# A decoder layer on one core: the o-product ahead of the weighted values, the Gram product on two output halves, and the reciprocal behind a quantising half

## The chip, the core and the metric

The kernel runs on one core of a Trainium2 chip. A core has TensorE (matmuls, which read SBUF and write PSUM), VectorE (DVE), ScalarE (ACT) and GpSimd (POOL) for element-wise work, and SyncE (SP), from which most transfers are issued. Each engine works through its own queue in order; engines wait for each other on semaphores. The metric is the device time of the program in microseconds (us); lower is better.

## The reference, cut to what matters

```python
x = layernorm(x + attn(x))         # 32 heads, 8 key/value heads, 4-bit weights with scales, rope, causal softmax
x = layernorm(x + xattn(x, ctx))   # linear attention, 8 heads of 64; softmax of q over features, of k over tokens
x = layernorm(x + ffn(x))          # ternary weights: sign(w) * (|w| > 0.7 * mean|w|), silu(gate) * up, down

# attn, per key/value head g with its 4 query heads
scores = q @ k.T / sqrt(128); probs = softmax(scores + causal)
out   += (probs @ v) @ Wo[g]
# xattn, per sequence and head h
context = softmax_tokens(k_h).T @ v_h          # v = ctx @ Wv, out = (q_h @ context) @ Wo
```

x and ctx are 16 sequences of 64 tokens of 512 numbers, so 1024 rows, worked as 8 tiles of 128 rows (two sequences each). All is computed to float32 exactness by splitting an operand into a high and a low float16 part.

## The kernel before

`prepare_block` turns the 4-bit weights into scaled float16 pairs. On the side it folds the cross-attention's Wv and Wo into one table `u` of 64 x 512: TensorE multiplies them per head into `u_ps` (line 148), VectorE copies them out.

`attention_block` runs 8 tiles x 8 steps, a step g being one key/value head with its four query heads. It is software pipelined over steps n: every engine has its function `step(i, g, n, phase)`, and the order of the statements in it is the order of its queue. TensorE in step n does: the projections `pj` of q and k (line 508, 60 matmuls of 128 columns) and `v_ps` (line 515, 12), the transposes `tr` of the probabilities of step n-2 (522), the scores of step n-1 (530, 12 matmuls of 64 columns), the weighted values `pv` of step n-2 (539, float32, 64 rows each, 4 records in the profile), and the o-product `oacc` of step n-3 (550, 12 matmuls of 512 columns). `pv` waits for `probs_t`, which ScalarE copies out of `tr` (712). The o-product waits for `c_lo` of step n-3, and at the first head of a tile for `residual`, since `oacc` must have been read.

ScalarE in step n, in this order: `qk_hi` of n-1 (708), `probs_t` (712), `c_hi`, the float16 copy of `pv` (716), `v_rows` (722), in the last step of a tile `xt_hi`, the high part of the next tile's columns of x (702), then four exponentials `probs` with their row sums (730).

VectorE in step n: rope products `by_cos` and `by_sin` (625, 628) from `pj`; masked scores `probs` (635) and their maximum `neg_max` (642); `c_lo` = `pv` - `c_hi` (647); in the last step of a tile `xt_lo` (609), for which the next tile's projections wait; the reciprocal `rcp` of the row sums (657); then, by phase, work for the ternary weights around `qk_lo` (616), for which the scores of the next TensorE step wait. In tiles 0 to 2 (phase "sum") that is one sum of absolute values before `qk_lo` and one after it (661), in tile 3 the thresholds, in steps 0 to 5 of tiles 4 to 7 (phase "quantise") half 0 of a chunk before `qk_lo` and half 1 after it, each of two operations, `below` (598) and `q_out` (603). In step g = 2 it adds the residual of the tile before into `z` (679, shown as keep_x_out), in steps 6 and 7 it normalises it. GpSimd adds the rope products into `rot` (742) and multiplies `probs` by `rcp` (748); the transposes `tr` of the next step wait for that. SyncE loads the chunks `ffn_in` (449) when their half buffers are free, stores `q_out` (467), and in one step of each tile also loads the next columns and residual rows (434, 441).

`cross_block` runs 8 tiles x 8 slots in the same manner (a slot is one 128-column part of one of the tile's two sequences). TensorE in a slot does: logits `kl` and `ql` (904, 910), the Gram product `gm` of slot n-2 (923: four float32 matmuls with 64 weight columns over 128 moving columns, accumulated over the four quarters j of the features; 8 records), transposes `trk` (932) and `trp` (939); in slots 2 and 6 `nb` = Gram times `u` (949), in slot 3 `ob`, the attention output (893: float32, 64 weight columns over 512 moving columns, the two sequences on PSUM partitions 0 to 63 and 64 to 127 in turn; 16 records). VectorE scales `nb` into `m_sb` (1016). `ffn_block` follows and is not touched.

## Time and profile before

| | us |
|---|---|
| median of 3 runs (range) | 1146.69 (1145.76 to 1148.56) |
| the profiled execution, its own time | 1146.67 |
| its span, first to last instruction | 1144.9 |
| preparation, up to the first projection | 118.8 |
| attention, up to the first cross-attention logits | 571.1 |
| cross-attention, up to the first transposes of the feed-forward part | 275.5 |
| feed-forward part | 179.5 |
| TensorE / VectorE / ScalarE / GpSimd busy | 997.5 / 811.4 / 500.2 / 353.3 |

The rows read from the trace stand further below. In a row of a timeline the first number is the start in us, the second the duration, then come engine, line, operation, output<-inputs, shape and how many instructions the row merges; a bracket at the end gives how long the engine had been idle and who released it. The duration of a matmul includes its latency, so what a matmul costs in a stream is the distance between starts.

### The profile page before, as it was taken

What the parts mean: (1) busy time and instruction counts of PE and PEld (TensorE: products, weight loads), DVE (VectorE), ACT (ScalarE), POOL (GpSimd) and SP (SyncE); (2) the same over time, 40 slices, a digit from 0 to 9 for tenths busy, and PEclk for the clock granted to TensorE, in tenths of its full rate; (3) what the DMA queues carried; (4) which work ended last, traced back from release to release, by engine and by line L of the source; (5) the groups of instructions that cost most, each with busy time, mean ns of one, the idle gap of its engine ahead of it and who ended that gap; (6) DMA issues with size and microseconds to landing.
All of it is one profiled execution on the core that took longest, in us unless ns stands there. A gap on an engine that the chain in (4) does not pass through costs nothing. (4 is left out here: it accounts for less than half of the span.)

```text
span 1144.9 us, 25062 instructions
## 1 busy us (share of the span) xinstructions
PE 997.5 (87%) x9098; PEld 655.9 (57%) x9104; DVE 811.4 (71%) x1443; ACT 500.2 (44%) x1274; POOL 353.3 (31%) x298
## 2 busy tenths in 40 slices
PE   3253699999989899999999978999999996999997
PEld 1010677777666677666767745666666663444443
DVE  7686587878747588887888857788898873443434
ACT  2254234343423343334333327777788762430330
POOL 2498222222212232222222224444555441000000
PEclk9999999999999999999999998999999997999999
DMA  9581122222111022231222303121111110000000
GB/s 305 187 316 61 57 93 65 86 73 83 57 52 52 25 86 83 73 111 37 87 78 85 103 29 89 56 66 60 64 28 40 64 43 10 1 1 28 10 1 37
DMA packets 43637, 82.41 MB, mean 72 GB/s; under 512 B 5712, under 2 KB 14288, under 8 KB 43568
## 3 DMA queue, kind: packets, MB, share of 16 engines
q1 hardware_dynamic: 41904, 80.22, 21.1%
q10 hardware_dynamic: 1664, 1.28, 0.4%
q8 instruction: 42, 0.69, 0.3%
q14 instruction: 27, 0.22, 0.1%
HBM read 70.99 MB, written 10.49 MB: 71 GB/s over the span
## 5 line engine op out<-in xcount | busy, mean ns | idle before, releaser
L508 PE MATMUL pj<-keep_xt_hi,keep_weights 128*128 128x128 f16 x2560 | 224.5, 221 | 28.9 <-PEq L70 16.9
L508 PEld LDWEIGHTS pj<-keep_xt_hi,keep_weights 128*128 128x128 f16 x2560 | 200.6, 99 | 46.3 <-issue 26.3
L508 PE MATMUL pj<-keep_xt_lo,keep_weights 128*128 128x128 f16 x1280 | 220.6, 221 | 0.0
L742 POOL TENSOR_TENSOR rot<-by_cos,by_sin 128x640 f32<-128x640 f32 x64 | 98.6, 1541 | 316.1 <-DVE by_sin L628 302.4
L550 PE MATMUL oacc<-keep_weights,c_hi 128*128 128x512 f16 x512 | 156.3, 388 | 1.6 <-DVE keep_x_out L679 1.6
L508 PEld LDWEIGHTS pj<-keep_xt_lo,keep_weights 128*128 128x128 f16 x1280 | 126.3, 99 | 0.0
L730 ACT ACTIVATE probs<-probs,neg_max 128x64 f32<-128x64 f32 x256 | 85.8, 336 | 83.6 <-DVE neg_max L642 83.5
L628 DVE TENSOR_TENSOR by_sin<-pj,keep_sin 64x640 f32<-64x640 f32 x128 | 105.2, 822 | 1.7
L712 ACT ACTIVATE probs_t<-tr 128x256 f32<-128x256 f32 x64 | 24.5, 383 | 178.9 <-PE tr L522 178.9
L1141 POOL TENSOR_TENSOR p_q<-p_q,q_rcp 128x512 f32<-128x512 f32 x64 | 66.8, 1044 | 105.5 <-DVE q_rcp L988 101.9
L550 PE MATMUL oacc<-keep_weights,c_lo 128*128 128x512 f16 x256 | 98.5, 385 | 0.0
L138 PE MATMUL scale_ps<-parts,pick 128*128 128x512 bf16 (+1 forms) x96 | 39.5, 554 | 60.6 <-DVE w L179 41.9
L550 PEld LDWEIGHTS oacc<-keep_weights,c_hi 128*128 128x128 f16 x512 | 45.6, 99 | 70.8 <-issue 26.7
L309 POOL TENSOR_TENSOR keep_weights<-w,keep_weights 128x1280 f32 (+1 forms) x24 | 70.8, 2975 | 23.4 <-ACT keep_weights L291 13.1
L625 DVE TENSOR_TENSOR by_cos<-pj,keep_cos 128x640 f32<-128x640 f32 x64 | 52.5, 821 | 34.3 <-PE pj L508 34.1
L616 DVE TENSOR_TENSOR qk_lo<-rot,qk_hi 128x640 f16<-128x640 f32 x64 | 54.2, 847 | 24.2 <-ACT qk_hi L708 24.2
L923 PE MATMUL gm<-e_t,c_t 128*64 128x128 f32 x512 | 69.5, 279 | 0.9 <-ACT e_t L1095 0.4
L923 PEld LDWEIGHTS gm<-e_t,c_t 128*64 128x64 f32 x512 | 54.2, 136 | 27.8 <-issue 25.3
L1083 ACT ACTIVATE e_k<-kl,k_bias,keep_xfac 128x512 f32<-128x512 f32 x64 | 49.9, 780 | 36.4 <-DVE k_bias L992 31.3
L984 DVE TENSOR_REDUCE k_neg<-kl 128x1 f32<-128x512 f32 x64 | 44.0, 687 | 29.7 <-PE kl L904 28.8
L716 ACT ACTIVATE c_hi<-pv 128x512 f16<-128x512 f32 x64 | 38.2, 597 | 61.0 <-PE pv L539 61.0
L748 POOL TENSOR_TENSOR probs<-probs,rcp 128x256 f32<-128x256 f32 x64 | 41.5, 649 | 72.0 <-DVE rcp L657 72.0
(180 smaller groups left out, 2276.1 us busy)
## 6 DMA issues: line engine op xcount, KB each, us to landing
ffn_in<-in_ffn_w SPq DMA_DIRECT2D x96, 256.0 KB, 3.0
keep_weights<-in_w_int SPq DMA_DIRECT2D x32, 640.0 KB, 5.7
ternary_scratch<-q_out SPq DMA_DIRECT2D x48, 128.0 KB, 1.7
keep_ffn_q<-ternary_scratch SPq DMA_DIRECT2D x24, 256.0 KB, 4.1
x_res<-in_x_rows SPq DMA_DIRECT2D x8, 256.0 KB, 3.5
x_scratch<-keep_x_out SPq DMA_DIRECT2D x8, 256.0 KB, 2.0
ffn_in<-in_c_rows SPq DMA_DIRECT2D x8, 256.0 KB, 2.8
keep_x_raw<-x_scratch SPq DMA_DIRECT2D x8, 256.0 KB, 3.7
```

Source lines behind the costliest of these rows:

```text
L309: nc.gpsimd.tensor_tensor(weights[:, g, k, 1, :], w32[:, k, :], weights[:, g, k, 0, :], ALU.subtract).then_inc(lo_pool, 1)
L508: last = nc.tensor.matmul(pj[:, cols], w[:, g, k, cols], xs[:, k * P:(k + 1) * P], start=(k == 0 and part == 0), stop=(k == KT - 1 and par ...
L550: last = nc.tensor.matmul(oacc[:], cs[:, (g - 3) % 2, cols], w[:, go, h, PC:WC], start=(go == 0 and h == 0 and part == 0), stop=(go == GRO ...
L616: nc.vector.tensor_tensor(qk_lo[:], rot[:], qk_hi[:], ALU.subtract).then_inc(qk_split, 1)
L625: nc.vector.tensor_tensor(by_cos[:].rearrange("p (h t) -> p h t", h=heads), src, cos[:, None, :].to_broadcast([P, heads, P]), ALU.mult)
L628: last = nc.vector.tensor_tensor(out[a:a + HALF], src[b:b + HALF], sin[b:b + HALF, None, :].to_broadcast([HALF, heads, P]), ALU.mult)
L730: last = nc.scalar.activation(probs[:, cols], probs[:, cols], ACT.Exp, bias=neg_max[:, h:h + 1], accum_out=psum_row[:, h:h + 1])
L742: nc.gpsimd.tensor_tensor(rot[:].rearrange("p (b h q) -> p h b q", b=2, h=GH + 1), by_cos[:].rearrange("p (h b q) -> p h b q", h=GH + 1, b=2),
L923: last = nc.tensor.matmul(gm[:, tk * P:(tk + 1) * P], c_t[:, bk, j * XD:(j + 1) * XD], e_t[:, bk, j, tk * P:(tk + 1) * P], start=(j == 0), ...
L984: nc.vector.tensor_reduce(k_neg[:], kl[:], AX.X, ALU.max, negate=True).then_inc(m["k_maxed"], 1)
L1083: nc.scalar.activation(e_k[:, s % 2, :], kl[:], ACT.Exp, bias=k_bias[:], scale=k_scale, accum_out=z_k[:, b, t:t + 1]).then_inc(m["k_exped" ...
L1141: nc.gpsimd.tensor_tensor(p3, p3, q_rcp[:, :, None].to_broadcast([P, XH, XD]), ALU.mult).then_inc(m["q_normed"], 1)
```

## The change

It does three things. In TensorE's step the o-product (of step n-3) is issued ahead of the weighted values (of step n-2) and no longer behind them. In VectorE's step the reciprocal moves down past two branches: in the "sum" phase (tiles 0 to 2) it then stands behind both sums and behind `qk_lo`, in the quantising steps behind half 0 and ahead of `qk_lo`, and in the remaining steps directly behind `c_lo` as before. In the cross-attention the four matmuls of the Gram product go to two halves of PSUM's partitions, quarters 0 and 1 to the lower, 2 and 3 to the upper, in the order 0, 2, 1, 3; the sum of the halves is left to the product with `u`, which now contracts over 128 rows, `u` standing in both halves (`u_ps`, `keep_u`, `g_t` and `gm` grow from 64 to 128 partitions).

```diff
@@ prepare_block
-        u_ps = ctx.enter_context(nc.psum_tensor("u_ps", [XD, XH * XD], F32))
+        u_ps = ctx.enter_context(nc.psum_tensor("u_ps", [P, XH * XD], F32))
...
-                last = nc.tensor.matmul(u_ps[:, cols], wv[:, cols], wo[:, cols], start=True, stop=True)
+                for half in range(2):
+                    last = nc.tensor.matmul(u_ps[half * XD:(half + 1) * XD, cols], wv[:, cols], wo[0:XD, cols],
+                                            start=True, stop=True)
@@ attention_block, TensorE's step, behind the scores
-                if live(n, 2, STEPS):
-                    pe.wait_ge(pt_copied, n - 1)
-                    reached(pe, c_lo_done, n - 2)
-                    ...                                   # pv
-                    last.then_inc(weighed, 1)
                 if live(n, 3, STEPS):
                     ...                                   # oacc
                     last.then_inc(o_done, 1)
+                if live(n, 2, STEPS):
+                    pe.wait_ge(pt_copied, n - 1)
+                    reached(pe, c_lo_done, n - 2)
+                    ...                                   # pv
+                    last.then_inc(weighed, 1)
@@ attention_block, VectorE's step
-                if live(n, 1, STEPS):
-                    dve.wait_ge(exped, n)
-                    reached(dve, normed, n - 1)
-                    nc.vector.reciprocal(rcp[:], psum_row[:]).then_inc(inverted, 1)
                 if phase == "sum":
                     ...
                 if quantising:
                     quantise(g // ROW_TILES, quant_unit(i, g), 0)
+                if live(n, 1, STEPS):
+                    dve.wait_ge(exped, n)
+                    reached(dve, normed, n - 1)
+                    nc.vector.reciprocal(rcp[:], psum_row[:]).then_inc(inverted, 1)
                 if live(n, 0, STEPS) and phase != "sum":
                     qk_low(n)
@@ cross_block, TensorE's slot
-                    for j in range(NT):
-                        last = nc.tensor.matmul(gm[:, tk * P:(tk + 1) * P], c_t[:, bk, j * XD:(j + 1) * XD],
-                                                e_t[:, bk, j, tk * P:(tk + 1) * P],
-                                                start=(j == 0), stop=(j == NT - 1))
+                    for r in range(NT // 2):
+                        for half in range(2):
+                            j = half * (NT // 2) + r
+                            last = nc.tensor.matmul(gm[half * XD:(half + 1) * XD, tk * P:(tk + 1) * P],
+                                                    c_t[:, bk, j * XD:(j + 1) * XD],
+                                                    e_t[:, bk, j, tk * P:(tk + 1) * P],
+                                                    start=(r == 0), stop=(r == NT // 2 - 1))
```

## Rows read from the trace of the kernel before

**Rows 1.** Timeline, one step of tile 1, TensorE: start, duration, operation, idle before.

```profile
229.48 0.28 PE L508 MATMUL pj<-keep_xt_hi,keep_weights 128*128 128x128 f16 x2
...
233.50 0.39 PE L522 MATMUL tr<-keep_ident,probs 128*128 128x128 f32 x2
...
234.05 0.19 PE L530 MATMUL scores_ps<-qk_hi,qk_lo 128*128 128x64 f16 x1
234.37 0.70 PE L539 MATMUL pv<-probs_t,v_rows 64*128 64x256 f32 x4
235.00 0.61 PE L550 MATMUL oacc<-keep_weights,c_hi 128*128 128x512 f16 x2
...
237.60 0.28 PE L508 MATMUL pj<-keep_xt_hi,keep_weights 128*128 128x128 f16 x2
```

**Rows 2.** The same stretch, VectorE.

```profile
229.88 0.18 DVE L657 RECIPROCAL rcp<-psum_row 128x4 f32<-128x4 f32 x1 [0.90 <-ACT probs L730]
...
230.71 0.82 DVE L616 TENSOR_TENSOR qk_lo<-rot,qk_hi 128x640 f16<-128x640 f32 x1
231.44 0.68 DVE L661 TENSOR_REDUCE abs_sums<-ffn_in 128x512 f32 x1
```

**Rows 3.** The same stretch, ScalarE.

```profile
235.12 0.60 ACT L716 ACTIVATE c_hi<-pv 128x512 f16<-128x512 f32 x1 [0.80 <-PE pv L539]
...
236.54 0.35 ACT L730 ACTIVATE probs<-probs,neg_max 128x64 f32<-128x64 f32 x1 [0.66 <-DVE neg_max L642]
...
237.88 0.72 ACT L708 ACTIVATE qk_hi<-rot 128x640 f16<-128x640 f32 x1
```

**Rows 4.** The same stretch, GpSimd.

```profile
230.14 0.61 POOL L748 TENSOR_TENSOR probs<-probs,rcp 128x256 f32<-128x256 f32 x1 [1.11 <-DVE rcp L657]
```

**Rows 5.** Timeline, TensorE, the first projections of tiles 1 to 6.

```profile
180.69 0.28 PE L508 MATMUL pj<-keep_xt_hi,keep_weights 128*128 128x128 f16 x2
...
246.12 0.28 PE L508 MATMUL pj<-keep_xt_hi,keep_weights 128*128 128x128 f16 x2 [0.24 <-DVE keep_xt_lo L609]
...
313.58 0.39 PE L508 MATMUL pj<-keep_xt_hi,keep_weights 128*128 128x128 f16 x2 [2.28 <-issue]
...
395.31 0.28 PE L508 MATMUL pj<-keep_xt_hi,keep_weights 128*128 128x128 f16 x2
...
462.37 0.28 PE L508 MATMUL pj<-keep_xt_hi,keep_weights 128*128 128x128 f16 x2 [1.38 <-DVE keep_xt_lo L609]
...
532.37 0.28 PE L508 MATMUL pj<-keep_xt_hi,keep_weights 128*128 128x128 f16 x2 [1.47 <-DVE keep_xt_lo L609]
```

**Rows 6.** Timeline, the last step of tile 1, ScalarE and VectorE.

```profile
243.23 0.60 ACT L716 ACTIVATE c_hi<-pv 128x512 f16<-128x512 f32 x1 [0.80 <-PE pv L539]
...
243.88 0.72 ACT L702 ACTIVATE keep_xt_hi<-keep_xt,keep_fac 128x512 f16<-128x512 f32 x1
...
245.24 0.74 DVE L609 SCALAR_TENSOR_TENSOR keep_xt_lo<-keep_xt,keep_fac,keep_xt_hi 128x512 f16<-128x512 f32 x1
```

**Rows 7.** Stretches: PE, PEld, DVE, ACT, POOL busy, then the granted clock, DMA.

```profile
314.00:317.00 3.00, 3.00 (x32) 3.00 (x31) 0.35 (x1) 0.00 (x0) 0.00 (x0) 0.53 0.46 167
```

**Rows 8.** Timeline, tile 5: TensorE's wait for the residual, VectorE's for a chunk.

```profile
493.33 0.59 PE L550 MATMUL oacc<-keep_weights,c_hi 128*128 128x512 f16 x2 [0.78 <-DVE keep_x_out L679]
...
507.93 0.49 DVE L598 TENSOR_SCALAR below<-ffn_in,thr 128x512 bf16<-128x512 f32 x1 [0.88 <-DMA ffn_in<-in_ffn_w]
...
509.22 0.82 DVE L616 TENSOR_TENSOR qk_lo<-rot,qk_hi 128x640 f16<-128x640 f32 x1
```

**Rows 9.** Timeline, cross-attention, a slot 3 on TensorE, and VectorE's wait before it.

```profile
919.32 0.86 DVE L1016 TENSOR_TENSOR m_sb<-nb,r_k 64x256 f32<-64x256 f32 x2 [0.62 <-PE nb L949]
...
919.87 0.38 PE L910 MATMUL ql<-keep_wqk_lo,xs 128*128 128x512 f16 x1
920.18 1.09 PE L923 MATMUL gm<-e_t,c_t 128*64 128x128 f32 x8
...
922.22 3.65 PE L893 MATMUL ob<-p_t,m_sb 128*64 128x512 f32 x16
```

More of the change, by code:

```diff
@@ L281, in _ @@
             act.dma_start(wv[:], ins["wv"]).then_inc(small_in, 16)
-            act.dma_start(wo[:], ins["wo"]).then_inc(small_in, 16)
+            act.dma_start(wo[0:XD, :], ins["wo"]).then_inc(small_in, 16)
             act.dma_start(keep["half_of"][:], ins["half_of"]).then_inc(small_in, 16)
@@ L532, in step @@
                     last.then_inc(scored, 1)
-                if live(n, 2, STEPS):
-                    pe.wait_ge(pt_copied, n - 1)
-                    reached(pe, c_lo_done, n - 2)
-                    gv = (g - 2) % NV
-                    for b in range(2):
-                        rows = slice(b * S, (b + 1) * S)
-                        last = nc.tensor.matmul(pv[:, b, 0:GH * S], v_rows[rows, gv, :], probs_t[rows, :],
-                                                start=True, stop=True)
-                    last.then_inc(weighed, 1)
                 if live(n, 3, STEPS):
@@ L553, in step @@
                     last.then_inc(o_done, 1)
+                if live(n, 2, STEPS):
+                    pe.wait_ge(pt_copied, n - 1)
+                    reached(pe, c_lo_done, n - 2)
+                    gv = (g - 2) % NV
+                    for b in range(2):
+                        rows = slice(b * S, (b + 1) * S)
+                        last = nc.tensor.matmul(pv[:, b, 0:GH * S], v_rows[rows, gv, :], probs_t[rows, :],
+                                                start=True, stop=True)
+                    last.then_inc(weighed, 1)
             schedule(pe, step, [(1, TILES - 1)])
@@ L796, in cross_block @@
         q_rcp = sb("q_rcp", [P, XH], F32)
-        g_t = sb("g_t", [XD, XH * XD], F32)
+        g_t = sb("g_t", [P, XH * XD], F32)
         m_sb = sb("m_sb", [P, 2, NT, XD], F32)
@@ L815, in cross_block @@
         trp = ps("trp", [P, D], F32)
-        gm = ps("gm", [XD, D], F32)
+        gm = ps("gm", [P, D], F32)
         ob = ps("ob", [P, D], F32)
@@ L1373, in decoder_layer @@
         hold(whole, "wqk_lo", [P, 2, XH * XD], F16)
-        hold(whole, "u", [XD, XH * XD], F32)
+        hold(whole, "u", [P, XH * XD], F32)
         hold(whole, "bo", [P, 1], F32)
```

## Prediction, made before the change was run

> **What bounds the kernel now.** I read the engines' shares on the page first: TensorE is busy in 997.5 of 1144.9 us. So each part is judged by what TensorE waits for. In the attention the timeline of one step shows it [rows 1]: 8.12 us from the first projection to the next one (229.48 to 237.60), in one unbroken stream but for one place. The last score starts at 234.05 and costs 0.03 in the stream; the weighted values start at 234.37. That gap of 0.29 us is the wait for `probs_t`. Behind it pv takes 0.63 and the o-product 2.60 us up to the next projection. VectorE and ScalarE each have slack in such a step: 0.90 us ahead of the reciprocal, 0.66 ahead of the exponentials [rows 2, 3]. The starts of the tiles [rows 5] show where it is otherwise: a "sum" tile takes 65.43 us (tile 1), a quantising tile 67.06 (tile 4) or 70.00 (tile 5), because there VectorE comes late with `qk_lo`, the residual [rows 8] and `xt_lo` (1.47 us of idle TensorE). In the cross-attention TensorE again runs without a gap [rows 9].
>
> **The order of pv and the o-product, a plain step.** The o-product now fills the gap. Scores end 4.60 us into the step, the o-product takes 2.60, pv 0.63. Going from 128-row matmuls to a form of another shape has a price of its own: from `ql` to `gm` it is 0.31 us where a matmul of 512 columns in a stream costs 0.22 (2.60/12), so 0.09. The step becomes 4.60 + 2.60 + 0.09 + 0.63 = 7.92 us: 0.20 saved, bounds 0 and 0.29.
>
> But `pv` comes 2.4 us later, and everything queued behind it does. ScalarE's `c_hi` starts 0.75 after pv's start (234.37 to 235.12); it waits in ScalarE's queue ahead of `v_rows`, of `xt_hi` and of the exponentials. I count from pv's start. The next operation but one can start 0.65 after `c_hi` [rows 6], at 1.40. The exponentials take 1.34 up to `qk_hi` [rows 3], 2.74; `qk_hi` with its signal 0.76, 3.50. There `qk_lo` can start.
>
> **The "sum" tiles (0 to 2), where both moves meet.** Here the reciprocal now stands behind `qk_lo` and the second sum. `qk_lo` starts at 3.50, the second sum 0.73 later [rows 2] at 4.23, the reciprocal 0.60 later at 4.83, GpSimd's normalising 0.26 after that (229.88 to 230.14, [rows 2, 4]), and it ends at 5.70; with the signal 5.74. The transposes of the next step want it at 0.63 + 4.02 = 4.65 (233.50 less 229.48). So TensorE waits 1.09, and the loop closes: pv to normalised 5.74, transposes and scores 0.58, o-product 2.60, 0.09 to the next pv, 9.0 us per step where it was 8.12. Neither move does this alone: with pv in its old place the loop lacks 2.7 us; with the reciprocal in its old place it is ready a microsecond earlier. No other wait joins: the residual is done by 5.9 and wanted at 6.3.
>
> **The end of a tile.** `xt_hi` starts at 1.40 after pv, takes 0.72 plus 0.03, and `xt_lo` 0.88 up to the projection (245.24 to 246.12, [rows 5, 6]): 3.03. pv itself takes 0.63, so TensorE stands idle 2.40 us at every tile's end, with nothing left behind pv to cover it. Before, the o-product covered this: 0.24 idle in tile 1, 1.38 and 1.47 in tiles 4 and 5.
>
> A "sum" tile then takes 8 x 7.92 + 7 x 1.08 (9.0 less 7.92; the first step has time enough) + 2.40 = 73.3 us. Against 65.43 that is +7.8 in tile 1. In tile 2 (67.46) an instruction wait of 2.28 already stood at its end and overlaps: +5.8. In tile 0, four such steps: +5.4. Together +19.0, bounds +12 and +23 (links of the loop 0.3 shorter or 0.2 longer in 18 steps).
>
> **Tile 3 and the quantising tiles.** In tile 3 the reciprocal stays: five steps save 0.20, the end costs 1.9, the residual about 1.1: +2.0. In tiles 4 to 7 the reciprocal goes behind half 0, ahead of `qk_lo`. `c_hi` ends at 1.35, `c_lo`, of the same size, at about 2.0, half 0 takes 1.29 up to `qk_lo` (507.93 to 509.22, [rows 8]) and ends at 3.3. The row sums are there at 2.9, so VectorE's wait of 0.90 is gone; the normalising is ready at 4.2 where 4.65 is wanted. `qk_lo` starts at 3.50 and takes 0.82, scores can start at 4.4 where the stream wants them at 4.86. So these steps run at 7.92. Two waits grow. The residual in step 2 already made the o-product wait 0.78 [rows 8], which is now issued 0.7 earlier: 1.24 per tile. In step 4 VectorE waits 0.88 for its chunk [rows 8], whose load is held up by the two other loads of that step; half 0 is now wanted 0.8 earlier, the wait is 1.7, and as the reciprocal, and so GpSimd and the transposes, now stand behind it, some 1.25 of it reach TensorE. A tile takes 63.36 + 2.40 + 1.24 + 1.25 = 68.25: +1.2 against 67.06, -1.75 against 70.00. With tiles 4, 5, 6 (as 5) and 7 (no next tile, -0.2): -2.5. Bounds -8 and +4.
>
> **The clock.** After the idle stretch of 2.28 us at 313.58 the granted clock was 0.53 over the next 3 us [rows 5, 7], about the lower level of 1.2 GHz; the projections lost 3 x 0.47 = 1.4, some 1.5 us. After 1.47 us of idling it stayed at 2.4 GHz. The new idle of 2.40 at six further tile ends is like the first. I take four falls, 4 x 1.5 = +6.0, bounds 0 and +9.
>
> **The tail of the attention.** In the last steps no projections stand between. The last but one pv, and with it the last exponentials, comes behind an o-product, +2.6; in the step after, the last pv stands behind another o-product, partly covered by the wait for `probs_t`, and `c_hi` and `c_lo` of the last step (1.4 us), which that product covered, are now bare; a product less is left behind it. I take +5.0, bounds +3 and +7.
>
> **The Gram product.** Its 8 records take 1.09 us, less one latency of 0.27: 0.117 apart, for 128 columns. `ob` has the same weights' width and four times the columns, on two halves in turn: 16 records in 3.65, less 0.59, 0.204 apart, not 4 x 0.117 [rows 9]. So its halves run side by side at nearly twice the rate, and the new order has the same pattern. I take 0.6 for the block of 1.02 (bounds 0.5 and 1.02): 0.42 saved in each of 64 slots. What of it counts is read slot by slot. In slots 2 and 6 VectorE idles 0.62 for `nb` [rows 9], so there it counts; in slot 3 `ob` follows, and it counts; in 4 and 5 about 0.2; in slots 7 to 1 VectorE is back to back and it counts for nothing. `nb` on 128 rows no longer changes the form, 0.09 twice. 1.6 per tile in seven tiles, 1.4 in tile 0 and the last slots: -12.6, bounds 0 and -15. The 8 further matmuls in the preparation lie in a stretch where TensorE waits for VectorE: 0.
>
> The Trainium skill (page "TensorE: Matmul & The Clock Gate", Part 3, The mechanism) says that weight loads overlap running matmuls only when they go to other row groups. The two halves share their rows, so by it the loads would come in line and the block would save nothing; the sum would be 12.6 higher. The spacing in `ob` speaks against it here.
>
> **Sum.** +19.0 + 2.0 - 2.5 + 6.0 + 5.0 - 12.6 = +16.9. The profiled execution took 1146.67 with 1144.9 of span, and it equals the median of 1146.69. 1146.7 + 16.9 = 1163.6, rounded **1164 us**, slower.
>
> **Rivals.** (a) The clock holds at the tile ends: 16.9 - 6.0 = +10.9, 1158. For it: only one row of such an idle stretch stands behind the fall. (b) The halves of the Gram product do not overlap: +29.5, 1176. For it: `gm` has a quarter of `ob`'s columns to hide its weight loads behind; against it the spacing in `ob`. (The Trainium skill's rule above gives this case.) (c) The other side, not slower: the loop in the "sum" tiles does not close. Its place is the transposes' wait for GpSimd; it decides from the point where the normalised probabilities come by 4.65 after pv and not 5.74. For that 1.1 us would have to go out of `c_hi`, exponentials, `qk_hi`, `qk_lo`, sum and reciprocal, all of which stand in fixed order in their queues. Then 18 waits of 1.08 are gone, and three further for the residual come back at 0.7: some -17.5, which gives 1146, no change. (d) The quantising tiles gain their whole bound of 8, since VectorE's stall for `qk_lo` weighs more than I count: 1158 too. (e) The change does not do what it says, in that pv waits for more than the o-product, `c_lo` at the head of it: the wait for `c_lo` of the step before is over by 2.1 after pv, against 5.2; I give this nothing.
>
> **Chances.** Forecast 0.50; (a) 0.22, (b) 0.09, (c) 0.07, (d) 0.12. A difference of 0.3% (3.4 us) is about what a measurement of this kernel can tell from no change. Of (c) half the weight is within it, some 0.02 of it faster; the rest, 0.93, is slower: faster 0.02, same 0.05, slower 0.93. The range takes in (a) and (d), their overlap with each other's bounds down to 1152, and most of the way to (b): 1152 to 1174.
>
> **What would show it.** In the "sum" tiles: `tr` (L524 in the new count) waiting about 1.1 us for GpSimd's probs in 18 steps, the step at 9.0 us. In quantising steps 7.9 us and no wait of the reciprocal for ScalarE. At tile ends the first `pj` with 2.3 us idle behind `xt_lo`, the clock after it near 0.5 in most. `gm` at about 0.07 us a record, `m_sb` hardly waiting. Wrong would be: `tr` without a wait, a span under 1150, or `gm` at 0.117.

## The result and the profile after

The changed kernel takes 1180.3 us (median of 4 runs, 1174.25 to 1180.33) against 1147.6 us before (1145.76 to 1150.14). The ratio is 1.027, 95% interval 1.0231 to 1.0309. The forecast was 1164 us with a range up to 1174: slower was right, the loss is twice the one forecast. The profiled execution has a span of 1178.5 us, 33.6 more than before, and is laid out here by stage. Each time is the distance between two starts on TensorE's timeline (first projection of a tile to the next one; `kl` for the cross-attention, `tx` for what follows; tiles 4 to 7 are counted up to the first projection of tile 7's last step, where the tail begins).

| Stage | forecast, us | measured, us |
|---|---|---|
| start of the attention (118.76 to 119.99) | 0 | +1.2 |
| tiles 0 to 2, without the clock (61.93, 65.43, 67.46 to 69.43, 75.32, 75.31) | +19.0 | +22.0 |
| tile 3 (81.73 to 87.31) | +2.0 | +5.6 |
| tiles 4 to 7, without the clock (264.25 to 271.91 in all) | -2.5 | +1.3 |
| clock behind the tile ends | +6.0 | +9.6 |
| tail of the attention (30.35 to 36.09) | +5.0 | +5.7 |
| cross-attention (275.48 to 264.08) | -12.6 | -11.4 |
| feed-forward | 0 | -0.4 |
| sum | +16.9 | +33.6 |

TensorE's waits of the changed kernel in the attention, summed (line, what it waited for, us in total, times, longest):

```profile
PE tr L524 <- POOL probs L750: 36.0, 26, 7.0
PE pj L510 <- DVE keep_xt_lo L611: 16.3, 7, 2.3
PE oacc L543 <- DVE keep_x_out L681: 5.4, 5, 1.3
...
PE scores_ps L532 <- DVE qk_lo L618: 0.7, 2, 0.4
```

The same view of before, for comparison:

```profile
PE tr L522 <- POOL probs L748: 8.7, 2, 4.5
PE scores_ps L530 <- DVE qk_lo L616: 7.4, 14, 1.1
...
PE pj L508 <- DVE keep_xt_lo L609: 4.5, 4, 1.5
```

The waits for `qk_lo` have gone (7.4 to 0.7), as the reciprocal's move should do. What came in is the waits of the transposes (8.7 to 36.0) and the tile ends (4.5 to 16.3; there `issue`, which means that the profile names no releaser, had another 2.3 before).

One step of tile 1 on the four engines, changed kernel, timeline (start, duration, engine, operation, idle before it); it answers to [rows 1 to 4]:

```profile
216.49 0.70 PE L553 MATMUL pv<-probs_t,v_rows 64*128 64x256 f32 x4
...
222.23 0.44 PE L524 MATMUL tr<-keep_ident,probs 128*128 128x128 f32 x2 [0.91 <-POOL probs L750]
```

```profile
217.24 0.60 ACT L718 ACTIVATE c_hi<-pv 128x512 f16<-128x512 f32 x1 [3.20 <-PE pv L553]
...
217.89 0.35 ACT L732 ACTIVATE probs<-probs,neg_max 128x64 f32<-128x64 f32 x1
...
219.22 0.73 ACT L710 ACTIVATE qk_hi<-rot 128x640 f16<-128x640 f32 x1
```

```profile
219.98 0.83 DVE L618 TENSOR_TENSOR qk_lo<-rot,qk_hi 128x640 f16<-128x640 f32 x1 [0.82 <-ACT qk_hi L710]
220.72 0.68 DVE L659 TENSOR_REDUCE abs_sums<-ffn_in 128x512 f32 x1
221.31 0.17 DVE L670 RECIPROCAL rcp<-psum_row 128x4 f32<-128x4 f32 x1
```

```profile
221.56 0.61 POOL L750 TENSOR_TENSOR probs<-probs,rcp 128x256 f32<-128x256 f32 x1 [5.12 <-DVE rcp L670]
```

The loop of the forecast stands there link by link: pv 216.49, `c_hi` 217.24, exponentials 217.89, `qk_hi` 219.22, `qk_lo` 219.98, second sum 220.72, reciprocal 221.31, normalising 221.56, transposes 222.23. From pv to the transposes it is 5.74 us, as worked out, and the step is 9.04 us where 9.0 was forecast.

The end of tile 1, which answers to [rows 6]: pv, then the first projection of tile 2 on TensorE; and what lies between on ScalarE and VectorE.

```profile
261.70 0.70 PE L553 MATMUL pv<-probs_t,v_rows 64*128 64x256 f32 x4
264.74 0.39 PE L510 MATMUL pj<-keep_xt_hi,keep_weights 128*128 128x128 f16 x2 [2.34 <-DVE keep_xt_lo L611]
```

```profile
262.45 0.60 ACT L718 ACTIVATE c_hi<-pv 128x512 f16<-128x512 f32 x1 [3.20 <-PE pv L553]
...
263.10 0.72 ACT L704 ACTIVATE keep_xt_hi<-keep_xt,keep_fac 128x512 f16<-128x512 f32 x1
```

```profile
263.86 0.75 DVE L611 SCALAR_TENSOR_TENSOR keep_xt_lo<-keep_xt,keep_fac,keep_xt_hi 128x512 f16<-128x512 f32 x1
```

From pv to the projection it is 3.04 us, idle 2.34 (3.03 and 2.40 forecast). The idle is the same at all ends but the last, where it is 2.26. The stretches behind them (PE, PEld, DVE, ACT, POOL busy, granted clock, DMA) answer to [rows 7]:

```profile
189.40:192.40 3.00, 2.98 (x30) 2.99 (x31) 1.99 (x4) 1.04 (x4) 0.34 (x1) 0.54 0.33 93
...
427.40:430.40 3.00, 3.00 (x39) 3.00 (x40) 1.56 (x3) 0.98 (x4) 0.61 (x1) 0.70 0.00 0
...
568.50:571.50 3.00, 3.00 (x29) 3.00 (x30) 1.56 (x3) 1.02 (x4) 0.61 (x1) 0.50 0.03 5
```

The clock fell at all seven ends (0.50 to 0.58 in the four left out). The projections of one step, from the first start to the last end, take 5.0 to 5.15 us there and 3.52 elsewhere, 1.5 to 1.6 us more each time; six of the seven falls are new.

In the cross-attention `gm` has become as short as forecast, and VectorE's wait for `nb` ahead of `m_sb` is smaller: first the block on the timeline ([rows 9] has it with 1.09 us), then both groups (busy, mean ns of one, idle before), and last the second group as it was before.

```profile
950.62 0.66 PE L927 MATMUL gm<-e_t,c_t 128*64 128x128 f32 x8
```

```profile
L927 PE MATMUL gm<-e_t,c_t 128*64 128x128 f32 x512 | 42.6, 287 | 1.6 <-ACT e_t L1100 1.0
...
L1021 DVE TENSOR_TENSOR m_sb<-nb,r_k 64x256 f32<-64x256 f32 x32 | 13.5, 422 | 4.7 <-PE nb L954 3.2
```

```profile
L1016 DVE TENSOR_TENSOR m_sb<-nb,r_k 64x256 f32<-64x256 f32 x32 | 13.5, 422 | 12.4 <-PE nb L949 12.2
```

A steady tile takes 31.05 us against 32.33.

### The profile page after: what moved, and what is told of

It is laid out like the page before. It is cut to its first block and busy times, and to the rows that moved or that the text cites. A ratio compares the mean times of both kernels' runs of the same rounds, so it can differ in the third digit from the quotient of the medians.

```text
span 1178.5 us, 25087 instructions
## 1 busy us (share of the span) xinstructions
PE 977.7 (83%) x9107; PEld 631.8 (54%) x9120; DVE 816.6 (69%) x1443; ACT 491.8 (42%) x1274; POOL 360.1 (31%) x298
## 3 DMA queue, kind: packets, MB, share of 16 engines
q10 hardware_dynamic: 1664, 1.28, 0.4%
## 5 line engine op out<-in xcount | busy, mean ns | idle before, releaser
L510 PE MATMUL pj<-keep_xt_hi,keep_weights 128*128 128x128 f16 x2560 | 235.3, 226 | 37.1 <-PEq L70 17.1
L510 PEld LDWEIGHTS pj<-keep_xt_hi,keep_weights 128*128 128x128 f16 x2560 | 203.1, 101 | 58.7 <-issue 49.0
L510 PE MATMUL pj<-keep_xt_lo,keep_weights 128*128 128x128 f16 x1280 | 230.2, 226 | 0.0
L510 PEld LDWEIGHTS pj<-keep_xt_lo,keep_weights 128*128 128x128 f16 x1280 | 129.9, 102 | 0.0
L750 POOL TENSOR_TENSOR probs<-probs,rcp 128x256 f32<-128x256 f32 x64 | 48.7, 761 | 200.7 <-DVE rcp L670 200.7
L649 DVE TENSOR_TENSOR c_lo<-pv,c_hi 128x512 f16<-128x512 f32 x64 | 44.3, 692 | 75.6 <-ACT c_hi L718 75.2
L138 PE MATMUL scale_ps<-parts,pick 128*128 128x512 bf16 (+1 forms) x89 | 35.2, 527 | 66.7 <-DVE w L181 48.0
L618 DVE TENSOR_TENSOR qk_lo<-rot,qk_hi 128x640 f16<-128x640 f32 x64 | 57.2, 894 | 45.4 <-ACT qk_hi L710 44.1
L293 ACT ACTIVATE keep_weights<-w 128x1280 f32 (+1 forms) x32 | 40.6, 1270 | 53.0 <-DVE w L181 51.7
L524 PE MATMUL tr<-keep_ident,probs 128*128 128x128 f32 x128 | 27.6, 298 | 42.3 <-POOL probs L750 42.0
```

Of the source, the lines that this page charges most:

```text
L510: last = nc.tensor.matmul(pj[:, cols], w[:, g, k, cols], xs[:, k * P:(k + 1) * P], start=(k == 0 and part == 0), stop=(k == KT - 1 and par ...
L618: nc.vector.tensor_tensor(qk_lo[:], rot[:], qk_hi[:], ALU.subtract).then_inc(qk_split, 1)
L750: nc.gpsimd.tensor_tensor(probs[:].rearrange("p (h k) -> p h k", h=GH), probs[:].rearrange("p (h k) -> p h k", h=GH), rcp[:, :, None].to_b ...
```

## The experiments

**One part at a time.** The three parts lie in different places of the code, so each can be made alone.

order_only: only the o-product ahead of pv.

```diff
-                if live(n, 2, STEPS):
-                    pe.wait_ge(pt_copied, n - 1)
...
                 if live(n, 3, STEPS):
                     go = (g - 3) % GROUPS
...
+                if live(n, 2, STEPS):
+                    pe.wait_ge(pt_copied, n - 1)
```

> Only the o-product moves ahead of the weighted values; reciprocal and Gram product as before. The theory (every part of the loss comes from the later pv, and each is additive): plain steps of the sum tiles run at 7.92 us with no wait of the transposes, because with the reciprocal in its old place the normalised probabilities come 3.8 us after pv and are wanted at 4.65; tile ends still idle 2.34 us and the projections behind them still take 5.1 instead of 3.5 us, 7 times; the two steps with GpSimd's all-reduce stay 1.6 and 2.0 us longer than before; the tail costs 5.7. Together about +8.7 (ends) + 9.7 (clock) + 3.6 + 6 (residual in five tiles) + 5.7 (tail) - 11 (56 steps at 0.20) = +23, so near 1169, if the quantising steps run at 7.9; up to 1175 if VectorE's wait for the exponentials, now 0.8 us ahead of half 0, makes qk_lo late there. The rival (the new order by itself is harmless, and the loss is the loop that both moves close together): within 5 us of before, 1143 to 1151.

Measured: 1182.6 us, ratio 1.0314 (1.029 to 1.0338). In the sum tiles plain steps do run at 7.92 us without a wait of the transposes. The loss is larger than expected because of the quantising tiles: 281.05 us for tiles 4 to 7 against 264.25 before. In step 3 of tile 5 (TensorE, then VectorE, then the stretch behind it with its granted clock, the third number from the end):

```profile
509.68 0.20 PE L530 MATMUL scores_ps<-qk_hi 128*128 128x64 f16 x1 [0.73 <-DVE qk_lo L616]
511.62 1.01 PE L541 MATMUL oacc<-keep_weights,c_hi 128*128 128x512 f16 x2 [1.41 <-DVE keep_x_out L679]
```

```profile
506.86 0.18 DVE L657 RECIPROCAL rcp<-psum_row 128x4 f32<-128x4 f32 x1 [0.89 <-ACT probs L730]
...
508.81 0.82 DVE L616 TENSOR_TENSOR qk_lo<-rot,qk_hi 128x640 f16<-128x640 f32 x1
```

```profile
509.70:516.50 6.80, 5.39 (x28) 2.14 (x28) 5.01 (x8) 0.00 (x0) 1.54 (x1) 0.75 0.32 116
```

VectorE stands 0.89 us for the exponentials, then half 0, so the scores wait for `qk_lo` in every quantising step: 0.6 to 1.1 us in tiles 5 and 6, 0.2 to 0.6 in tiles 4 and 7. In the new order this place needs the reciprocal behind half 0. The clock did something else here than was expected: by the length of the first projections it fell at three of the seven tile ends only, but also in step 3 of tiles 5 and 6, behind two idles of 0.73 and 1.41 us, and each of these steps took 12.0 us where the same step of tiles 4 and 7 took 10.0.

gram_only: only the two output halves of `gm`, with the fold in the preparation.

```diff
+                    for r in range(NT // 2):
+                        for half in range(2):
+                            j = half * (NT // 2) + r
```

> Only the Gram product on two output halves (with the fold of the preparation that it needs). The theory: the block of eight records shrinks from 1.09 to 0.66 us, cross-attention loses 11.4 us as in the changed kernel, nothing else moves: 1135 to 1136. Rival: part of the gain of the cross stage in the changed kernel came from a later start or from another arrangement of its transfers: then 1140 or more. A second rival: the preparation's start, 1.2 us later in the changed kernel, is a cost of the wider fold: then the first projection is at 120.0 here too and not at 118.8.

Measured: 1138.3 us, ratio 0.9928 (0.9911 to 0.9945), -8.3 by the ratio; in its profile the cross stage takes 264.50 us, 11.0 less than before. The stage's gain is its own. The whole gained less than the 11.4 expected: in the profile the attention, whose instructions are those of before, is 1.5 us longer, and at its tile ends TensorE has other idles that name no engine than before (1.14 and 1.41 us where there was one of 2.28); what they are is looked at under gram_rcp_unrolled. The first projection came at 117.6: the later start of the changed kernel is not a cost of the wider fold (over all profiles here it lies between 117.6 and 120.0).

rcp_only: only the reciprocal, behind the sums and behind half 0.

```diff
-                if live(n, 1, STEPS):
-                    dve.wait_ge(exped, n)
...
                 if quantising:
                     quantise(g // ROW_TILES, quant_unit(i, g), 0)
+                if live(n, 1, STEPS):
+                    dve.wait_ge(exped, n)
```

> Only the reciprocal moves behind the sums (sum tiles) and behind half 0 (quantising tiles). The theory: with pv in its old place the sum tiles stay at 8.12 us a step with no wait of the transposes (the loop lacks 2.7 us); in the quantising tiles VectorE no longer stands 0.9 us for the exponentials ahead of half 0, qk_lo comes earlier and the steps of 8.6 to 9.2 us shrink by 0.3 to 0.6 each: 5 steps in each of 4 tiles, -5 to -8, so 1139 to 1142. GpSimd's normalising takes 1.1 us instead of 0.6 there, which the slack of 1.1 us ahead of it covers. Rival (the reciprocal's move hurts by itself, as the normalising comes late for the transposes even with pv in its old place): slower than before by 3 us or more.

Measured: 1133.4 us, ratio 0.9876 (0.9859 to 0.9893), -14 us, more than expected. The sum tiles stand at 8.12 us a step, but for two waits of the transposes of 1.10 us at the start of tile 0. Of the quantising steps nearly all are at 8.12 where tiles 5 and 6 had 8.65 to 9.2, and tiles 4 to 7 take 257.65 us, 6.6 less than before. The profiled execution is the slowest of the four, at 1137.9, and holds two idles of 2.0 us at tile ends, so it does not show where the rest of the 14 comes from.

The three ratios multiply to 1.0314 x 0.9928 x 0.9876 = 1.011; the change as a whole has 1.027. So 1.6%, 18 us, belong to parts meeting. By the profiles it is two things of opposite sign: in tiles 0 to 2 the change as a whole loses 22 us more than order_only and rcp_only together, and in tiles 3 to 7 it loses 5 less than they do, which fits: the reciprocal's move mends what the order spoils in the quantising steps.

sum_rcp_old: the changed kernel with the reciprocal ahead of the sums in the sum tiles.

```diff
+                if live(n, 1, STEPS) and phase == "sum":
+                    dve.wait_ge(exped, n)
...
                 if phase == "sum":
...
-                if live(n, 1, STEPS):
+                if live(n, 1, STEPS) and phase != "sum":
```

> The changed kernel, but in the sum tiles the reciprocal stands in its old place ahead of the two sums; in the quantising tiles it stays behind half 0. The theory of the closed loop: the 20 waits of the transposes for the normalised probabilities (0.9 to 1.1 us each) are gone, the sum steps run at 7.92 us, and of the 22 us that they and their pipeline gaps cost about 2 come back as waits for the residual: 1158 to 1161. The rival (the loop is closed by pv alone, through exponentials and qk_hi, and the reciprocal has no part): the steps stay near 9.0, 1176 to 1181.

Measured: 1155.3 us, ratio 1.0087 (1.0058 to 1.0116), 25 us below the changed kernel by the medians and 21 by the two ratios. The waits of the transposes fall from 26 to 5, 17.4 us in all:

```profile
PE tr L524 <- POOL probs L754: 17.4, 5, 7.3
```

The sum steps run at 7.92 us, but for 8.58 where the residual is waited for. The loop needs both moves; that is shown from both sides, by this run and order_only, and by rcp_only. The tile ends are unchanged (16.3 us in 7 waits).

gram_rcp: Gram product and reciprocal, pv in its old place: the changed kernel with the first diff of this section turned round.

> The Gram product and the reciprocal's move together, the weighted values in their old place ahead of the o-product. The theory (these two have nothing in common, and each gave its gain alone): the two ratios multiply, 0.9928 x 0.9876 = 0.9805, 1125 us (1122 to 1128). Rival: part of the two gains is the same time, as the shared tail between attention and cross-attention: 1130.

Measured: 1128.1 us, ratio 0.9831 (0.9802 to 0.9859). The interval takes in the product of the two ratios, 0.9805; this version is faster than both kernels.

**The tile ends.** early_split: in a tile's last step `xt_hi` ahead of `c_hi`, `xt_lo` ahead of `c_lo`.

```diff
+                if g == GROUPS - 1 and live(n, 0, STEPS - 1):
+                    split_x(i + 1)
                 if live(n, 2, STEPS):
                     act.wait_ge(weighed, n - 1)
...
+                if g == GROUPS - 1 and live(n, 0, STEPS - 1):
+                    split_x(i + 1)
                 if live(n, 2, STEPS):
                     dve.wait_ge(c_hi_done, n - 1)
```

> The changed kernel, but in the last step of a tile the splitting of the next tile's input (xt_hi on ScalarE, xt_lo on VectorE) stands ahead of c_hi and c_lo instead of behind them, so it no longer waits for pv. The theory: the 2.3 us of idle TensorE at each of seven tile ends are gone (-16.3), and with them the falls of the clock there (five to seven projections of 5.1 instead of 3.5 us, -8 to -11): 1153 to 1157, with the first projection right behind pv and its length 3.5 us. The exponentials of that step then start 0.7 us sooner, so its waits of the transposes shrink too. Rival (the tile end is held by something else that comes as late, as v_projected or the columns' transfer): the idle stays, 1176 or more.

Measured: 1167.5 us, ratio 1.0172 (1.0141 to 1.0203). Half of what was expected: tile 0's end closes, but 1.5 to 2.2 us stay at the others. Two causes can be read. TensorE's code for tiles 1 to 6 is one loop body, and at its end a jump leads back to its start, the turn of the loop. The idle at the first turn names no engine:

```profile
260.95 0.23 PE L510 MATMUL pj<-keep_xt_hi,keep_weights 128*128 128x128 f16 x1 [2.19 <-issue]
```

And `xt_lo`, beside GpSimd's `rot` (257.58 to 259.12), now takes 1.28 us where it took 0.75:

```profile
258.39 1.28 DVE L611 SCALAR_TENSOR_TENSOR keep_xt_lo<-keep_xt,keep_fac,keep_xt_hi 128x512 f16<-128x512 f32 x1
```

split_unrolled: the same, with TensorE's tile loop written out.

```diff
-            schedule(pe, step, [(1, TILES - 1)])
+            schedule(pe, step, [])
```

> The kernel with the early split, with TensorE's loop over six tiles written out, so that TensorE takes no jump between tiles. The theory (the 1.5 to 2.2 us of idle that were left at its tile ends are the turn of the loop, whatever the profile names beside them): the ends of tiles 1 to 6 show no wait above 0.3 us and the waits for instructions inside the first projections (0.3 to 0.6 us) are gone, 10 to 12 us less with the clock: 1155 to 1158. Rival (xt_lo is late on VectorE, as the profile names it): the idle at five ends stays at 1.5 to 1.9, 1164 to 1168.

Measured: 1164.0 us, ratio 1.0167 (1.0136 to 1.0197). Against the 1.0172 of early_split this is no difference clear of noise, and the time is the rival's. In the trace both theories have a part. No wait for instructions is left and the first projections of tiles 1 to 7 take 3.52 us, so the clock held behind idles of 0.96 to 1.52; the idles themselves stay, smaller, as `xt_lo` stands behind the row maxima and still takes 1.28.

last_pv_first: the changed kernel with the old order of pv and o-product in each tile's last step.

```diff
+                for part_of in ((weigh, o_product) if g == GROUPS - 1 and phase != "past" else (o_product, weigh)):
+                    part_of()
```

> The changed kernel, but in the last step of each tile the weighted values stand ahead of the o-product, as before the change. The theory (a tile's end needs 2.6 us of work behind pv for two reasons: the split of the next tile's input waits for pv, and TensorE's turn of the tile loop leaves it without instructions for 2 to 3 us behind the last ones; the o-product covers both): the idle of 2.3 us at seven tile ends falls to what the kernel before has there (0.1 to 1.5), and the clock falls at one to three of them: -11 to -15 for the idle, -6 to -9 for the clock, -3 more as the first steps of the sum tiles find the probabilities ready: 1180 less 20 to 27, 1153 to 1160, below the 1167 of the early split. Rival (the early split has already removed all that belongs to the order, and the rest comes with the turn whatever the order is): 1165 or more.

Measured: 1164.7 us, ratio 1.018 (1.0158 to 1.0203): 15.7 less than the changed kernel by the medians, 10 by the ratios, not the 20 to 27 expected. At the end of tile 1 VectorE had finished `xt_lo` at 259.29, and TensorE went on 0.7 us later:

```profile
258.55 0.74 DVE L615 SCALAR_TENSOR_TENSOR keep_xt_lo<-keep_xt,keep_fac,keep_xt_hi 128x512 f16<-128x512 f32 x1
```

```profile
260.00 0.28 PE L510 MATMUL pj<-keep_xt_hi,keep_weights 128*128 128x128 f16 x2 [1.38 <-DVE keep_xt_lo L615]
262.87 0.23 PE L510 MATMUL pj<-keep_xt_hi,keep_weights 128*128 128x128 f16 x1 [0.46 <-issue]
```

The wait is put down to `xt_lo`, but that had been done for 0.7 us. What is left to explain it is the turn of the loop, behind which 0.46 more follows inside the projections; this run alone doesn't show it.

after_unrolled: the changed kernel, only TensorE's loop written out.

> The changed kernel with TensorE's loop over six tiles written out and nothing else. The theory (in the changed kernel the tile end is held by xt_lo alone, which waits for c_hi and c_lo, which wait for pv; the turn of the loop lies under that wait): the idle stays at 2.3 us at all seven ends, the projections behind it still take 5.1 us where the clock falls, and the time stays within 3 us of the changed kernel, 1174 to 1181, varying with the number of falls. Rival (the turn of the loop is part of the 2.3 us): the idle falls below 2 at the ends of tiles 1 to 6, 1165 to 1172.

Measured: 1178.5 us, ratio 1.0286 (1.0251 to 1.0321), no difference from the changed kernel. All seven ends idle 2.26 or 2.27 us, still for `xt_lo`. So in the changed kernel the split alone holds the tile end, as forecast; what the turn costs lies hidden under it and comes out when the split is mended.

fill_ends: 18 matmuls that nobody reads, behind pv at each tile's end, to hold the clock.

```diff
+                    for _ in range(18):
+                        nc.tensor.matmul(tr[:, 2 * P:4 * P], w_hi[:, g, 0, 0:P], w_hi[:, g, 0, 0:2 * P],
```

> The changed kernel with 18 matmuls of 256 columns, whose result nobody reads, behind pv in the last step of each tile but the last: about 1.9 us of work in the 2.3 us in which TensorE stands idle there. It computes the same outputs. The theory (the projections of 5.1 instead of 3.5 us come from the granted clock, which falls only because TensorE stood idle): the length of a tile stays but for the clock, the first projections take 3.5 us, and 6 to 7 times 1.6 us are gone: 1169 to 1171 against an execution of 1180 (1174 if only three falls were there to be saved). Rival (the idle is not what slows them; the projections wait for loads or signals): 5.1 us stay, 1180.

Measured: 1191.7 us, ratio 1.037 (1.0327 to 1.0413), slower than both rivals allowed. At the first and the last end, where no turn backwards is taken, the idle shrank to 0.27 and 0.19 us and the first projections took 3.52: the clock held. At the other five the instructions ran out twice:

```profile
258.67 2.14 PE L558 MATMUL tr<-keep_weights 128*128 128x256 f16 x18
262.76 0.28 PE L510 MATMUL pj<-keep_xt_hi,keep_weights 128*128 128x128 f16 x2 [1.95 <-issue]
...
265.99 0.29 PE L510 MATMUL pj<-keep_xt_hi,keep_weights 128*128 128x128 f16 x1 [1.83 <-issue]
```

With these matmuls in the body the ends in the loop cost more than in any other run. As a test of the clock it is good for two ends only.

**The quantising steps.** In the changed kernel GpSimd's normalising takes 0.61 us in a sum step, and in the quantising steps this (GpSimd, VectorE, TensorE, tile 5):

```profile
517.72 1.18 POOL L750 TENSOR_TENSOR probs<-probs,rcp 128x256 f32<-128x256 f32 x1 [1.86 <-DVE rcp L670]
```

```profile
517.60 0.83 DVE L618 TENSOR_TENSOR qk_lo<-rot,qk_hi 128x640 f16<-128x640 f32 x1
```

```profile
518.95 0.44 PE L524 MATMUL tr<-keep_ident,probs 128*128 128x128 f32 x2
```

`qk_lo` began 0.12 us sooner and ended at 518.43; the normalising ended at 518.90, 0.47 later. The transposes start 4.20 us into the step and not 4.02, and the step takes 8.14 us. In the plain steps of tiles 4 and 7 the order of starts is the other way: GpSimd keeps its 0.61, `qk_lo` takes 1.16, and the step stays at 7.92. This one is from tile 4:

```profile
447.62 0.61 POOL L750 TENSOR_TENSOR probs<-probs,rcp 128x256 f32<-128x256 f32 x1 [1.34 <-DVE rcp L670]
```

```profile
447.75 1.16 DVE L618 TENSOR_TENSOR qk_lo<-rot,qk_hi 128x640 f16<-128x640 f32 x1 [0.21 <-ACT qk_hi L710]
```

Whoever starts second waits, and a tenth of a microsecond decides who that is. The Trainium skill (page "SBUF — State Buffer", "SBUF: two separate sides") says the same: a VectorE instruction with two inputs in SBUF and one of GpSimd share a pair of ports that the first to start holds to its end. The trace agrees, with 1.18 and 1.16 us for the second.

rcp_behind_qk_lo: the changed kernel with the reciprocal behind `qk_lo` in the quantising steps.

```diff
                 if live(n, 0, STEPS) and phase != "sum":
                     qk_low(n)
+                if live(n, 1, STEPS) and quantising:
+                    dve.wait_ge(exped, n)
```

> The changed kernel, but in the quantising steps the reciprocal stands behind qk_lo instead of ahead of it. In the changed kernel GpSimd's normalising starts beside VectorE's qk_lo there and takes 1.1 to 1.27 us instead of 0.61, which makes the transposes 0.2 us late in most of those steps. Theory one (the two engines hold each other up only where both read two operands at once, as qk_lo does): the normalising takes 0.6 us again, but starts 0.8 later; it ends 0.3 us later than now and costs 0.2 to 0.3 us more in 24 steps, 1184 to 1187. Theory two (any work of VectorE slows it): it takes 1.1 us or more there too, and the steps lose 0.7 to 0.8 each, 1194 or more. Theory three (it does not matter, as the transposes wait for something else): 1180.

Measured: 1184.6 us, ratio 1.0351 (1.0329 to 1.0372). The time is theory one's, and so is the length of the normalising:

```profile
527.35 0.76 POOL L754 TENSOR_TENSOR probs<-probs,rcp 128x256 f32<-128x256 f32 x1 [3.27 <-DVE rcp L676]
```

The normalising takes 0.76, yet its later start outweighs that: the steps take 8.60 us. That is 0.46 to 0.68 more each, not the 0.2 to 0.3 of theory one; by the profiles the time came out at its figure only since the clock fell at two ends here, and at seven in the changed kernel. The place chosen by the change, ahead of `qk_lo`, is the better one.

**Versions that keep what helps.** best2 is the changed kernel with the reciprocal of sum_rcp_old, the early split, and pv first behind the last projections; best3, whose line follows, has pv first in each tile's last step too.

```diff
+                for part_of in ((weigh, o_product) if g == GROUPS - 1 or phase == "past" else (o_product, weigh)):
```

> All three parts of the change, mended where the runs so far show their cost: the reciprocal in its old place in the sum tiles, the next tile's split ahead of c_hi and c_lo in a tile's last step, and the old order of pv and the o-product in the steps behind the last projections. The theory: from 1155 (sum_rcp_old) the tile ends give back 7 x 2.3 = 16, the clock at them some 8, the tail 4: 1127 (1122 to 1131). Left against gram_rcp are 0.2 us less in each plain step, and 1.2 us more at the residual in five tiles and 1.6 and 2.0 us more at the two all-reduces. Rival (a clock that falls elsewhere instead, or the residual's wait taking the saved time): 1135 to 1145.

> The changed kernel mended at every place found so far: reciprocal in its old place in the sum tiles, the early split, and pv ahead of the o-product in each tile's last step and in the steps behind the last projections. The theory: against best2 (1140) the idle of 1.1 to 2.5 us at seven tile ends is gone, 12 in all, and most of 5 us of slow clock behind them: 1123 to 1127, about even with gram_rcp (1128). Rival (the ends stay as in best2, the split and the turn being late on their own): 1138 to 1141.

Measured: 1140.5 us, ratio 0.9945 (0.9926 to 0.9964), and 1141.3 us, 0.9956 (0.9935 to 0.9978). Both are 13 to 18 us above what was expected, where the rivals had them. Waits for `xt_lo` of 12.2 us stay in best2 and 9.7 in best3, and 6.7 for the residual in best2. The new order paid in none of the versions tried: it gives 0.2 us in a plain step and takes more at the ends, the residual and the two all-reduces.

gram_rcp_unrolled is gram_rcp with TensorE's loop written out, by the diff of split_unrolled.

> Gram product and reciprocal moved, pv in its old place (1128), TensorE's tile loop written out. The theory: the waits for instructions at the turns (1.5 + 0.7 at the first, 0.4 to 0.9 inside the projections of four more) are gone, xt_lo still costs 0.5 to 1.0 at five ends: 1128 less 5 to 7, 1121 to 1123. Rival (the o-product behind pv covers the turn, so that it costs nothing in the old order): 1126 to 1129.

Measured: 1120.8 us, ratio 0.9783 (0.9764 to 0.9801), 7 us below gram_rcp, and with the next one the fastest version. In gram_rcp TensorE stood 0.5 to 1.5 us at the five turns and 0.4 to 0.9 more inside the next projections; here no wait for instructions is left.

gram_rcp_split_unrolled has the early split besides.

> As gram_rcp_unrolled, and with the next tile's split ahead of c_hi and c_lo in a tile's last step. The theory: xt_lo comes 0.7 us sooner on VectorE, as it no longer stands behind c_lo, and the 0.5 to 1.0 us of idle at five ends shrink to 0 to 0.3: 2 to 3 us below gram_rcp_unrolled, 1118 to 1121, the fastest version. Rival (in the old order the split is bound by what stands ahead of c_lo, the row maxima, and c_lo comes later in turn): the same as gram_rcp_unrolled.

Measured: 1121.6 us, ratio 0.9786 (0.977 to 0.9802): no difference. The idles of 0.41 to 0.60 us at three ends became 0.35 to 0.54; the rival holds.

## Why the forecast was right in direction and half in size

- **A plain step of 7.92 us.** Right: 7.92 to 7.93 in the plain steps of tiles 3, 4 and 7, and in those of the sum tiles of order_only.
- **The loop in the sum tiles.** Right in its links, its 5.74 us and its step; rival (c) fell. The sum was 3.0 short: tile 0 has the wait in six steps where four "such steps" were counted, and its first step took 0.6 longer.
- **The tile end.** Right: 2.26 to 2.34 us idle at seven ends, held by the split behind pv (after_unrolled, early_split).
- **The clock: mis-sized.** "I take four falls, 4 x 1.5 = +6.0"; it was six new ones of 1.6, +9.6. The count is not fixed. In rcp_behind_qk_lo the same seven idles brought two falls, at the second and the third end. Here are the third and the fourth, with 0.56 and 1.00:

```profile
339.90:342.90 3.00, 3.00 (x32) 3.00 (x33) 2.35 (x5) 0.98 (x4) 0.41 (x1) 0.56 0.00 0
427.50:430.50 3.00, 2.97 (x54) 2.98 (x55) 1.56 (x3) 1.05 (x4) 0.61 (x1) 1.00 0.00 0
```

  One run of the changed kernel at 1174.25 among three at 1180.3 would be four falls fewer; it has no profile, so that is not shown.
- **The quantising tiles: the step that failed.** "So these steps run at 7.92" counted 0.61 us for a normalising that takes 1.10 to 1.27 beside `qk_lo`; eight plain steps of tiles 5 and 6 took 0.22 to 0.30 more each, 1.9 of the 3.8 that were missing, and their four steps with a wait 0.2 to 0.4 more each. The remaining 1.0 is in the forecast's sum: tile 6 stood at 69.54 before and not at 70.00, and for tile 7 its own terms, seven steps of 7.92 and the two waits, give 57.93 against 57.65, +0.3 and not -0.2. The two waits were well sized: 1.0 to 1.3 us for the residual against 1.24, and up to 1.4 for the chunk against 1.25:

```profile
546.08 0.44 PE L524 MATMUL tr<-keep_ident,probs 128*128 128x128 f32 x2 [1.41 <-POOL probs L750]
```

  In all +1.3 where -2.5 stood, within the bounds of -8 and +4. No rival had the port: the forecast had said that the normalising would be ready at 4.2, with 0.45 of room. It starts 3.6 us after pv, as that needs, but the forecast did not look at what runs beside it.
- **Tile 3: the other step that failed.** "five steps save 0.20, the end costs 1.9, the residual about 1.1: +2.0" left out two steps with GpSimd's all-reduce, which took 1.6 and 2.0 us more. Its input is VectorE's `asum`, behind a reciprocal that waits for the later exponentials. Before and after:

```profile
326.30 0.19 DVE L584 TENSOR_REDUCE asum<-abs_sums 128x3 f32<-128x48 f32 x1
```

```profile
330.59 0.43 POOL L753 PARTITION_ALL_REDUCE gsum<-asum  x1 [6.09 <-issue]
337.92 1.52 POOL L742 TENSOR_TENSOR rot<-by_cos,by_sin 128x640 f32<-128x640 f32 x1 [6.89 <-issue]
```

```profile
354.44 0.19 DVE L586 TENSOR_REDUCE asum<-abs_sums 128x3 f32<-128x48 f32 x1
```

```profile
358.61 0.43 POOL L755 PARTITION_ALL_REDUCE gsum<-asum  x1 [5.96 <-issue]
366.44 1.52 POOL L744 TENSOR_TENSOR rot<-by_cos,by_sin 128x640 f32<-128x640 f32 x1 [7.40 <-issue]
```

  `asum` comes 2.99 us after that step's first projection (323.31) before, and 4.96 after it (349.48) now; the all-reduce starts 4.29 and 4.17 us behind it, and the waiting transposes come 16.76 and 19.11 us after that projection. So the 1.97 us went through to TensorE, and 0.4 of GpSimd's own came on top. The runs bear out the link to the order of pv: `asum` stands at 2.98 or 2.99 in all six versions with pv in its old place, and at 4.96 or 4.97 in the eleven with it moved, order_only among them. The 3.6 us are one pair of profiles: the two steps together took 30.8 to 33.2 us in the six and 33.0 to 36.8 in the eleven, as GpSimd's next operation starts 7.2 to 8.2 us behind the all-reduce.
- **The tail.** +5.7 against +5.0, within its bounds.
- **The Gram product.** Right for the block: from its start to that of `trk` it is 0.59 us in the stream where it was 1.02, and 0.6 was taken. What of it counts was a little less than read: -11.4 for -12.6 (1.28 a steady tile for 1.6). Rival (b) fell. The Trainium skill's rule on weight loads (page "TensorE: Matmul & The Clock Gate", Part 3, The mechanism), cited with it, would have left the block at 1.02; the measurement decides against it here.
- **The later start.** 1.2 us that no run ties to the change.

Four terms were too low by 3.0 to 3.8 us and three by 0.7 to 1.2, against 0.4 the other way. The range, 1152 to 1174, was drawn round (a) and (d) below and part of the way to (b) above; it had no width for several small costs of the later pv missed at once.

## What to carry to other kernels

When an operation moves later, follow every operation queued behind it round the loop until it meets its own start; two moves that each have slack can close a loop together. Work at the end of a loop's body may cover more than one thing: here the o-product covered both the split of the next input and part of TensorE's turn of the loop, and mending the first only shows the second. When an instruction of GpSimd gets a new neighbour on VectorE, price it by a row in which the two run side by side.

## What the runs showed of the hardware beyond that

- **TensorE's turn of a loop can cost up to 2.2 us of idle and 0.2 to 0.9 more inside the next matmuls** (2.19 and 0.39 in early_split, 1.52 and 0.67 in gram_rcp, where the o-product stands behind pv); with the loop written out both are gone (gram_rcp to gram_rcp_unrolled, -7 us). It varies: in rcp_only, whose attention is that of gram_rcp, it is 2.06 and 2.00 at two turns and nothing at the other three. What decides it stays open.

- **The mean granted clock (0.980 before, 0.927 after) misleads.** In the preparation, before and after, the record says 1.00 and 0.50:

```profile
35.00:40.00 5.00, 2.70 (x7) 0.56 (x6) 4.67 (x10) 2.76 (x3) 0.37 (x1) 1.00 1.01 363
```

```profile
35.00:40.00 5.00, 2.83 (x8) 0.56 (x6) 4.68 (x9) 2.89 (x3) 0.37 (x1) 0.50 0.92 317
```

  Three matmuls of 512 columns take 1.24 to 1.25 us in both. In the changed kernel three of them had taken 0.71 us at 22.89, so there the clock had risen before it fell to the 0.50 on record; in the kernel before, such three took 1.25 already at 22.78. So in these two traces a record of 1.00 ahead of the first rise goes with the length of 0.50.
